# A new order of the attention steps in one pass over a sequence: score steps in twos, maxima, mixing and denominators moved

## What was changed

FFN_ORDER is written out as one list. The score steps come in twos (2 and 3, 4 and 5, 6 and 7 closer together), "aT" goes behind "low", the first maxima stay ahead of the last selection step ("top", 3), "pvT" goes ahead of the projections, "mix" goes behind the second maxima, the normalization of a later sequence moves from the end to the middle, the denominators ("denT", "weights") stand between the maxima 6 and 7, and the maxima 7 come behind "weights". The side steps are given their banks by the new order. LAST_ATTENTION has other marks. A front part that follows the recurrent layer lists its bank jobs in the order in which its parts are run.

```diff
--- before.py
+++ after.py
@@ -52,22 +52,15 @@
 
 
 NG, GH = 4, 4
-BETWEEN = {0: ["v", "mT1", "blocks"], 1: ["xT", "aT"], 2: ["low", "gate", "pv0"], 3: [("qk", 0), "omix1"],
-           4: [("qk", 2)], 5: [("shift", 1), ("qk", 4)], 6: [("shift", 3), ("qk", 6)], 7: [("shift", 5), ("qk", 7), "vmix0"], 8: [("shift", 7)]}
-AFTER = {2: [("top", 0), "omix0", "pv1", ("top", 1)], 3: [("top", 2), ("qk", 1)],
-         4: [("shift", 0), ("top", 3), "mix", "res", ("qk", 3)],
-         5: [("shift", 2), "pvT", ("qk", 5)], 6: ["mT0", ("shift", 4)],
-         7: [("shift", 6), "vmix1"], 8: ["vmix2", "vmix3", "stats", "denT", "weights", "normalize"]}
 STAGE_OF = {"denT": "attend", "weights": "attend", "blocks": "output", "aT": "output", "res": "output", "mT1": "attend", "v": "attend", "stats": "norm", "normalize": "norm"}
 STAGE_OF.update({f"omix{j}": "output" for j in range(2)})
-FFN_ORDER = []
-for k in range(9):
-    if k < 8:
-        FFN_ORDER.append(("attend", ("scores", k)))
-    FFN_ORDER += [(STAGE_OF.get(what, "front"), what) for what in BETWEEN.get(k, ())]
-    if k and k % 2 == 0:
-        FFN_ORDER.append(("attend", ("values", k // 2 - 1)))
-    FFN_ORDER += [(STAGE_OF.get(what, "front"), what) for what in AFTER.get(k, ())]
+ATTEND_STEPS = [("scores", 0), "v", ("scores", 1), "mT1", "blocks", "xT", ("scores", 2), "low", "aT", ("scores", 3), "gate", "pv0",
+                ("values", 0), ("top", 0), "omix0", ("top", 1), ("values", 1), "pv1", "pvT", ("top", 2), ("qk", 0), ("qk", 1),
+                ("scores", 4), ("shift", 0), ("top", 3), "omix1", ("scores", 5), ("shift", 1), "mix", ("qk", 2), ("qk", 3),
+                ("values", 2), "stats", "res", ("qk", 4), "normalize", ("scores", 6), ("shift", 2), ("qk", 5), ("scores", 7), ("shift", 3),
+                "vmix0", ("qk", 6), "mT0", ("shift", 4), ("values", 3), ("shift", 5), ("qk", 7), "vmix1", ("shift", 6), "vmix2",
+                "denT", "weights", ("shift", 7), "vmix3"]
+FFN_ORDER = [(STAGE_OF.get(what, "attend" if what[0] in ("scores", "values") else "front"), what) for what in ATTEND_STEPS]
 FFN_BANKS, side = {}, 0
 for stage, what in FFN_ORDER:
     name, c = what if isinstance(what, tuple) else (what, None)
@@ -142,14 +135,14 @@
 
 
 
-LAST_ATTENTION = parts(FFN_ORDER, [(("scores", 0), [("pre", "stats")]), (("scores", 1), [("pre", "normalize")]), (("values", 0), [("pre", "xT")]),
-                                   (("scores", 3), [("pre", "conv3"), ("pre", "conv2")]), ("omix1", [("pre", "conv1"), ("pre", "conv0")]),
-                                   (("scores", 4), [("pre", "silu")]), (("values", 1), [("pre", "proj0"), ("pre", "proj1"), ("front", "norms")]),
-                                   (("scores", 5), [("front", "beta"), ("front", "keys"), ("front", "gates"), ("next", "stats")]),
-                                   (("scores", 6), [("front", "tq"), ("next", "normalize")]), (("values", 2), [("front", "gram00"), ("front", "gram01"), ("next", "xT")]),
-                                   (("scores", 7), [("front", "gram02"), ("front", "gram03"), ("front", "X0_0"), ("next", "conv3"), ("next", "conv2")]),
-                                   (("shift", 7), [("front", "gram10"), ("front", "gram11"), ("next", "conv1"), ("next", "conv0")]),
-                                   (("values", 3), [("front", "gram12"), ("front", "gram13"), ("next", "silu")]),
+LAST_ATTENTION = parts(FFN_ORDER, [(("scores", 0), [("pre", "stats")]), (("scores", 1), [("pre", "normalize")]), (("scores", 2), [("pre", "xT")]),
+                                   (("scores", 3), [("pre", "conv3"), ("pre", "conv2")]), (("values", 0), [("pre", "conv1"), ("pre", "conv0")]),
+                                   ("omix0", [("pre", "silu")]), (("values", 1), [("pre", "proj0"), ("pre", "proj1"), ("front", "norms")]),
+                                   (("scores", 4), [("front", "beta"), ("front", "keys"), ("front", "gates"), ("next", "stats")]),
+                                   (("scores", 5), [("front", "tq"), ("next", "normalize")]), (("values", 2), [("front", "gram00"), ("front", "gram01"), ("next", "xT")]),
+                                   ("res", [("front", "gram02"), ("front", "gram03"), ("front", "X0_0"), ("next", "conv3"), ("next", "conv2")]),
+                                   (("scores", 6), [("front", "gram10"), ("front", "gram11"), ("next", "conv1"), ("next", "conv0")]),
+                                   (("scores", 7), [("front", "gram12"), ("front", "gram13"), ("next", "silu")]),
                                    ("weights", [("front", "X0_1"), ("next", "proj0"), ("next", "proj1")])])
 
 FIRST_INVERSE = parts(DELTA_ORDER, [(INVERSE[1], ["blocks", "aT"]), (INVERSE[5], ["omix0"]), (INVERSE[8], ["omix1"]), (INVERSE[11], ["res"])])
@@ -401,7 +394,12 @@
 
         def ffn_phase(base, early=()):
 
-            phase = [Jobs([job for job in ffn_jobs(("front",)) if job[0] not in early], base, 1)]
+            first = ffn_jobs(("front",))
+            if early:
+                first = []
+                for taken in [taken for _, taken in LAST_SCAN] + [FRONT_REST]:
+                    first += [job for stage, what in FFN_ORDER if stage == "front" and what in taken for job in FFN_BANKS.get(what, ())]
+            phase = [Jobs(first, base, 1)]
             last = ((("output",), 1),) if early else ()
             for stages, times in ((("attend", "front"), 1), (("attend", "front", "output"), B - 2), (("attend", "output"), 1)) + last:
                 jobs = ffn_jobs(stages)
```

## The program it belongs to

```python
x = x + 0.5 * ffn_ref(layernorm(x), Wq, Wk, Wv, Ws, Wd, Wo)   # attention layer, first phase
x = x + attn_ref(layernorm(x), ...)                            # recurrent layer
x = x + 0.5 * ffn_ref(layernorm(x), Wq, Wk, Wv, Ws, Wd, Wo)   # attention layer, second phase

def ffn_ref(x, Wq, Wk, Wv, Ws, Wd, Wo):                        # H, DH, E, K = 16, 64, 8, 2
    q = einsum('btc,hdc->bhtd', x, Wq)
    k = einsum('btc,hdc->bhtd', x, Wk)
    w, sel = top_k(einsum('btc,hec->bthe', x, Ws), K)
    mix_v = einsum('bthk,bthke->bthe', sigmoid(w), one_hot(sel, E))
    v = einsum('bthe,bted->bhtd', mix_v, einsum('btc,edc->bted', x, Wv))
    probs = softmax(einsum('bhid,bhjd->bhij', q * DH ** -0.5, k))
    attn = einsum('bhij,bhjd->bihd', probs, v)
    _, sel_o = top_k(einsum('btc,hec->bthe', x, Wd), K)
    mask_o = one_hot(sel_o, E).sum(axis=3)
    return einsum('bthe,bthd,efd->bthf', mask_o, attn, Wo).sum(axis=2)
```

## Where the time went without the edit

| | |
|---|---|
| median of 3 runs | 1105.45 us (1104.97 to 1107.2) |
| profiled execution: its own time / its span | 1110.6 us / 1108.9 us |
| TensorE matmuls busy | 974.5 us, 88% |
| VectorE busy | 713.4 us, 64% |
| ScalarE busy | 523.8 us, 47% |
| GpSimd busy | 223.9 us, 20% |
| chain of work that ended last | PE 64%, DVE 19%, ACT 8%, issue 5% |

### Its profile

How to read it: one execution, slowest core, us unless ns; L and a number is a source line. 1 busy time by engine, 2 the same in 40 slices (tenths; PEclk the granted TensorE clock), 3 DMA queues, 4 the chain that set the end, 5 groups by cost and what they waited for, 6 DMA issues and landing times.

```text
span 1108.9 us, 37966 instructions
## 1 busy us (share of the span) xinstructions
PE 974.5 (88%) x16714; PEld 756.1 (68%) x16714; DVE 713.4 (64%) x1441; ACT 523.8 (47%) x1104; POOL 223.9 (20%) x245
## 2 busy tenths in 40 slices
PE   4689999999989987899999988889998999999984
PEld 2557777776777765777777766666767776777773
DVE  4766777768777656466656546566776778667621
ACT  2255564645556453333334333154554646556452
POOL 7210221213212133011111100101321213122111
PEclk9699999989999998889999989599999999999997
DMA  4010101101010000000000001010101101010101
GB/s 118 12 21 7 20 11 18 25 3 25 8 20 17 11 7 7 2 3 3 3 3 3 3 3 21 1 21 7 21 7 21 20 9 25 8 20 13 16 7 43
DMA packets 46273, 17.00 MB, mean 15 GB/s; under 512 B 36768, under 2 KB 46112, under 8 KB 46112
## 3 DMA queue, kind: packets, MB, share of 16 engines
q1 hardware_dynamic: 45296, 14.19, 6.6%
q10 hardware_dynamic: 816, 0.39, 0.1%
HBM read 3.04 MB, written 1.05 MB: 4 GB/s over the span
## 4 chain that ended last, share of the span: by engine, by line
PE 64%; DVE 19%; ACT 8%; issue 5%; POOL 2%; DMA 0%; SPq 0%; POOLq 0%; DVEq 0%; ACTq 0%
PE bank L1261 10%; PE bank L1416 8%; DVE negm L920 7%; PE bank L1243 6%; PE bank L1302 5%; PE bank L1232 5%; PE bank L1266 5%; PE bank L1223 4%; ACT PT L1034 3%; ACT yT L1101 2%; DVE qkl L914 2%; PE bank L1224 2%; PE bank L1225 2%; PE bank L1216 2%; PE bank L1211 2%
## 5 line engine op out<-in xcount | busy, mean ns | idle before, releaser
L920 DVE TENSOR_REDUCE negm<-bank 128x2 f32<-128x512 f32 x256 | 164.8, 686 | 97.2 <-PE bank L1232 94.5
L1034 ACT ACTIVATE PT<-bank 128x512 f32<-128x512 f32 x256 | 139.5, 599 | 73.7 <-PE bank L1245 71.7
L1047 ACT ACTIVATE qkh<-bank 128x512 fp32r<-128x512 f32 x128 | 76.9, 600 | 137.0 <-PE bank L1225 136.6
L691 POOL TENSOR_TENSOR bdo<-maskP,own 128x512 f32<-128x512 f32 x64 | 99.7, 1589 | 153.9 <-DMA maskP<-maskT 153.9
L1261 PE MATMUL bank<-PT,v 128*32 128x256 f32 x2048 | 128.4, 391 | 1.6 <-ACT PT L1034 1.3
L914 DVE TENSOR_TENSOR qkl<-bank,qkh 128x512 fp32r<-128x512 f32 x128 | 87.9, 687 | 62.8 <-ACT qkh L1047 62.2
L1040 ACT ACTIVATE attn<-bank 128x256 f32<-128x256 f32 x128 | 70.0, 653 | 92.0 <-PE bank L1261 90.6
L1261 PEld LDWEIGHTS bank<-PT,v 128*32 128x32 f32 x2048 | 90.7, 166 | 30.4 <-issue 15.4
L1223 PE MATMUL bank<-xTh,Wh 128*128 128x256 f32 x256 | 90.5, 354 | 23.4 <-DVE qkl L914 12.0
L1232 PE MATMUL bank<-qkh 64*128 64x256 f32 x512 | 67.8, 340 | 36.9 <-DVE negm L920 36.7
L684 POOL TENSOR_TENSOR bdv<-mixT,own_pair 128x256 f32<-128x256 f32 x64 | 46.6, 759 | 223.7 <-DVE mixT L909 223.7
(11 more groups left out here) (213 smaller groups left out, 1907.1 us busy)
## 6 DMA issues: line engine op xcount, KB each, us to landing
pvT<-pv SPq DMA_DIRECT2D x256, 32.0 KB
maskP<-maskT SPq DMA_DIRECT2D x64, 32.0 KB, 1.9
x<-L_attn_hidden_states SPq DMA_DIRECT2D x1, 896.0 KB, 8.8
out<-x SPq DMA_DIRECT2D x1, 896.0 KB, 4.8
bdv<-L_ffn_Wq SPq DMA_DIRECT2D x1, 512.0 KB, 4.7
bdv<-L_ffn_Wk SPq DMA_DIRECT2D x1, 512.0 KB, 6.6
bdv<-L_ffn_Wv ACTq DMA_DIRECT2D x1, 256.0 KB, 5.3
bdv<-L_ffn_Wo SPq DMA_DIRECT2D x1, 256.0 KB, 7.1
```

The source lines that it names most:

```text
L691: pool.tensor_tensor(bdo[:, j:j + 8, :, :], maskP[:, :, j:j + 8].rearrange("p e l -> p l e").unsqueeze(2).to_broadcast([P, 8, 8, E]), own4 ...
L920: dve.tensor_reduce(negm[:, :, DH * (h % 2) + h // 2], bank[b][:, :].rearrange("p (n j) -> p n j", n=NT), X, ALU.max, negate=True).then_in ...
L1034: act.activation(PT[:, slot + a, :, :], read(f"ST{c}{a}")[:, :].rearrange("p (t i) -> p t i", t=NT), ACT.Exp, scale=DH ** -0.5).then_inc(f ...
```

## Expected

TensorE was taken to set the pace, busy 88% of the span, with only its idle time open to change. 1105.45 - 25 (waits) - 5 (clock) + 2 (last passes) = 1077.5 us; predicted 1078 us, range 1064 to 1096.

## Timing with the edit

The edit saved 5.8% of the run time.

The changed kernel takes 1041.97 us (median of 4 runs, 1041.02 to 1044.92) against 1106.33 us for the kernel before (median of 4 runs): a ratio of 0.942, with a 95% interval of 0.9396 to 0.9447. That is 64 us or 5.8% faster, more than twice the 27 us forecast and outside the range of 1064 to 1096 us. The profiled execution spans 1039.3 us against 1108.9 us, 69.6 us less, so about 5 us of what the two traces differ by is this pair of executions.

The account below looks back on a forecast made before the run.

Parts of the forecast that it names:

- the direction: Whole kernel: faster by over 0.2% at chance 0.83, within that at 0.07, slower at 0.10.
- The sum per pass: TensorE in attention passes: 2.3 us of waits gone, 0.5 us added, net 1.8 us; about 25 us over 14 passes.
- new wait: Second score step waits for the last maxima, queued on VectorE behind the denominators: about 0.5 us a pass added.
- the four waits listed: Behind projection low part, residual addition and two close pairs of maxima: 0.47 + 0.94 + 0.91 + 0.53 us; 2.3 us to go.
- The clock: TensorE after waits: fewer waits should spare some stretches at the lower clock, about 5 us in all.
- values 2 cover the mix and the low parts: Ahead of the residual product: values 2 give the mix and low parts time to finish; part of the 2.3 us.
- a side bank only for the first two projections: The two first projections would no longer alternate with output work in one bank; part of the 2.3 us.
- The last passes: Last pass of each phase, with no front work between score steps in twos: gives back about 2 us.

Follow-up runs that it names:

- first half of the new order: New order up to the projection of step 1, output mixing 1 left between projections 0 and 1, old order after; against the kernel before: 1111.09 us, ratio 1.0044.
- second half of the new order: Old order up to score step 4, values 1 and output mixing 1 left ahead of it, new order after; against the kernel before: 1077.19 us, ratio 0.976.

## Review

### Why the prediction was right on the direction and wrong on the size

**The main cause.** The new order takes away nearly all time in which TensorE waits in an attention pass: about 3.4 us before, 0.2 to 0.4 us in an undisturbed pass after. Over twelve passes, six in each attention phase, this is 35.4 us of the 69.6 us by which the two profiled executions differ (the medians, 1106.3 and 1042.0 us, differ by 64 us). Another 25.1 us in the same passes is shorter busy time of the same matmuls. A phase has seven passes with both attention and front work and a last one without front work. The rest of the 69.6 us: 9.4 us in the two seventh passes, 6.7 us in the recurrent layer and 2.8 us in the opening ahead of the first of the twelve were gained, 6.7 us in the last passes of the two phases together and 3.1 us in the first pass of the second phase were lost.

**The sum per pass was the step that failed.** The prediction put 2.3 us of waits gone against 0.5 us of a new wait, net 1.8 us a pass and 25 us in all. The pass at the full clock fell from 46.7 to 42.74 us, 4.0 us. The errors of its terms add up. Of the four waits listed, 2.85 us in all, everything went and not 2.3 us. The waits listed were only the four largest; two smaller ones (0.21 us for the transposed input and 0.37 us for the last maxima) went too. The new wait, for the last maxima behind the denominators, is 0.23 us instead of 0.5 us, and one of 0.18 us for the exponentials came beside it. That makes 3.0 us; the fourth microsecond is the next point. Over the 14 passes that the prediction counted, 70 us went (60.5 us in the twelve and 9.4 us in the seventh passes) where it put 25 us and 5 us for the clock. With the denominators put back behind the last maxima a pass had 0.37 us of wait ahead of these maxima instead, and the kernel took 1039.7 us against 1042.0 us, no difference outside the intervals: placing the denominators is neither gain nor loss here.

**A term was missing: the matmuls themselves take about 1 us less in a pass.** At the full clock, the busy time of a pass is 43.3 to 43.5 us before and 42.3 us after. In the kernel before, the last matmuls of a score step are followed 0.33 us later by matmuls with another stationary operand (128 rows instead of 64), be it a transposition in full float32 or a projection in float32r; where score steps or maxima follow, the next begins after 0.23 us:

```profile
247.45 0.40 PE L1245 MATMUL bank<-nmT,sel 64*128 64x512 f32 x2
247.78 0.44 PE L1275 MATMUL bank<-ident,negm 128*128 128x128 f32 x2
...
258.74 0.39 PE L1245 MATMUL bank<-nmT,sel 64*128 64x512 f32 x2
259.07 0.39 PE L1223 MATMUL bank<-xTh,Wh 128*128 128x256 f32 x1
```

```profile
774.57 0.40 PE L1243 MATMUL bank<-nmT,sel 64*128 64x512 f32 x2
774.80 0.41 PE L1241 MATMUL bank<-qkh 64*128 64x256 f32 x4
```

The first two pairs are the kernel before, the last the changed one. The new order makes fewer such changes of kind: in one pass the shape of the stationary operand changes 29 times from group to group instead of 35 times. The first matmuls behind a change are slower by about 0.1 us as well (0.34 us from the first score matmuls to the next behind a transposition, 0.24 us behind another score step), so six changes fewer at 0.1 to 0.2 us are, as an estimate, 0.6 to 1.2 us. No run changed only this. The halves fit it: with the first half of the new order alone a pass at the full clock was busy for 42.6 us, with the second alone for 42.9 us. Matmul durations are modelled, so the size is only as good as the difference of start times.

**The clock was named but too small.** The prediction allowed 5 us. Before, 7 of the 12 passes show a granted clock of 0.93 to 0.96, that is, stretches at 1.2 instead of 2.4 GHz, and the five full passes among them took 1.4 to 2.8 us longer; after, none does. With 12 us for the closer matmuls, about 13 us of the 25.1 us busy time is left for the clock, 8.4 us of it in those five passes. The fall comes just behind the two waits of 0.94 and 0.91 us before projection 4 and before the next maxima, whose ends lie 1.9 us apart: after the second one, four matmuls took 0.80 us in a pass that fell and 0.50 us in the next, which did not. The Trainium skill ("TensorE: Matmul & The Clock Gate", Part 1) says that the clock is gated by how busy the engine has lately been; the traces agree as far as the falls stand behind such waits. Leaving out the first interval of each phase, in one profiled execution of each kernel: with 0.90 and 0.69 us added to the changed kernel 2 of 10 passes fell; with 0.94 and 0.91 us in the kernel before 5 of 10; with 1.86 and 0.91 us, where only the first half of the order was changed, 9 of 10. With one wait of 1.09 us and one of 0.26 us 3.4 us ahead of it, in the new order with the output mixing 1 put back, none of 10 fell. That the pair alone decides it is not shown: the rest of the pass differs between these kernels too.

**What covers what.** The prediction said that values 2 cover the mix and the low parts ahead of the residual product. In the kernel before, the residual addition could not start until the last selection step and the mix were done: its product began at 267.77, and projection 4, which needs that bank, followed the addition at 272.85.

```profile
270.51 0.69 DVE L900 TENSOR_TENSOR mask<-gsel 128x512 f32<-128x512 f32 x1
271.24 0.50 DVE L907 SCALAR_TENSOR_TENSOR mix<-egate,mask 128x128 f32<-128x128 f32 x2
271.77 0.71 DVE L909 STREAM_TRANSPOSE mixT<-mix 128x512 f32<-128x512 f32 x1
272.41 0.38 DVE L958 SCALAR_TENSOR_TENSOR x<-bank,x 128x256 f32<-128x256 f32 x1
```

"TensorE: Matmul & The Clock Gate" ("Architectural detail") in the Trainium skill states that VectorE's queue is strictly first in, first out, and the trace agrees: these four instructions stand in program order, each begun 0.5 to 0.7 us after the one ahead. This part held: in the new order the mix is done before the residual product begins (794.43 and 795.46), the addition starts 0.4 us after the product ends (797.93), and with only the second half of the new order the waits behind the residual and the maxima were gone. But the earlier mix alone would not have removed the wait. The order also deals out the side banks, and it moved the residual product from the bank of projection 4 to that of projection 5, which starts at 799.51 when the addition is over. With projection 4 made to wait for the addition even so, TensorE waited 0.90 us there, nearly the old 0.94 us. The prediction named a side bank only for the first two projections.

For the output mixing 1 the forecast had half its role: that it no longer stands between the first two projections, which now take one side bank each. It did not say that this step joins the halves. Between score steps 4 and 5 it covers ScalarE's exponentials of step 4. With the whole new order but this one step put back, a wait of 1.09 us stood there, another of 0.26 us at projection 1, and the kernel took 1063.9 us, 22 us more. With the second half alone plus this one step in its new place it took 1053.9 us against 1077.2 us without. The first half alone, in which values 1 leave the place where VectorE works off its queue, was 0.4% slower than before, with a residual wait of 1.86 instead of 0.94 us.

**The last passes.** The prediction gave back 2 us for the last pass of each phase, where there is no front work between the score steps in twos. The sign was right and the size too small: 6.7 us. From its first score step the last pass of phase 1 took 46.1 us instead of 41.8 us to the first inverse step of the recurrent layer, and that of phase 2 took 53.7 us instead of 51.4 us to the end. Of the 6.7 us, 4.7 us is longer busy time, at a granted clock of 0.85 and 0.81 instead of 0.92 and 0.87. Whether the order brings the lower clock there was not tried. Kernel before, then changed kernel:

```profile
387.74:429.50 41.76, 34.41 (x441) 23.92 (x440) 24.69 (x70) 21.10 (x45) 9.77 (x7) 0.92 0.02 6
1057.47:1108.90 51.43, 32.87 (x469) 26.88 (x468) 10.37 (x13) 19.94 (x43) 10.63 (x8) 0.87 0.09 27
```

```profile
351.86:398.00 46.14, 37.50 (x444) 24.64 (x440) 23.06 (x66) 21.22 (x45) 9.63 (x7) 0.85 0.02 4
985.56:1039.30 53.74, 34.49 (x469) 28.36 (x468) 9.11 (x11) 20.16 (x43) 10.69 (x8) 0.81 0.09 26
```

**The recurrent layer and the edges.** From the first inverse step to phase 2, where the order was not changed, it is 227.4 against 220.7 us, 6.7 us. Most of that is a stretch at the lower clock in the one profile and not in the other, at the same distance (26.5 us) from the first inverse step; kernel before, then changed kernel:

```profile
456.00:486.00 30.00, 27.03 (x478) 21.30 (x476) 13.91 (x49) 8.28 (x23) 5.38 (x3) 0.77 0.01 2
```

```profile
424.50:454.50 30.00, 28.12 (x621) 22.43 (x618) 18.69 (x64) 11.52 (x31) 5.38 (x3) 1.00 0.01 3
```

In the profiles of all six kernels of the experiments this stretch to phase 2 took 220 to 222 us, also in the one with only the first half of the new order, so it does not hang on the second half; what brought the clock back sooner was not tried and stays open. The first pass of phase 2 was 3.1 us longer (67.6 to 70.8 us), at a clock of 0.73 instead of 0.76. It took 67.3 us with the first half alone and 69.6 to 71.2 us in every kernel with the second half, so it goes with the second half; why was not tested. The 2.8 us of the opening are not clear of the scatter: the same opening took 46.6 us in the kernel with two waits added to later passes, 42.2 us in the changed kernel and 45.0 us before.

### What to carry to other kernels

When engines that run in order share one list, ask for each accumulator bank who reads it last, how long that engine's queue then is, which work of TensorE stands between, and which step takes that bank next; one covering step in the wrong place (here 1.1 us of output mixing) was worth 22 us in the whole kernel. Parts of a reordering do not add: 29 us and -4 us for the halves, 64 us for the whole, so try the whole before discarding a half. Sum all waits of a pass, the small ones too, and price with them the lower clock that may follow where two stand close together. Price the passes at the ends of a pipeline by themselves: here the last ones gave back 6.7 us.

### What the runs showed of the hardware that was not expected

- The granted clock of TensorE fell behind waits of under 1 us: two waits of 0.94 and 0.91 us with 1 us of matmuls between them were followed at once, in 5 of 10 passes, by a stretch at 1.2 GHz that cost 1.4 or 2.8 us. Over three kernels the passes that fell were more where the sum of the two waits was larger (1.6 us, 2 of 10; 1.85 us, 5 of 10; 2.8 us, 9 of 10), in one profiled execution of each.
- The same pass of matmuls, at the full clock in both kernels, is about 1 us (2%) shorter when steps of the same kind stand together: 0.33 us from a score group to one whose stationary operand has another shape, 0.23 us to one of the same shape.
